# Layer 1's attention in a two-layer kernel: the first half's output banks are copied ahead of the second half's first tile, the exponentials' sums get two places, and the next image's normalisation is laid around that seam

## The chip, the cores and the metric

The kernel runs on one core of one Trainium2 chip. The time is the device time of one execution, in microseconds (us); a run of the whole program processes all eight images. Lower is better.

## The reference

For each of 8 images of 512 channels and 32 x 32 = 1024 positions, in float32:

```python
# layer 0: group norm (32 groups), 8-head attention (64 channels a head), projection, residual
xn = group_norm(x, norm_w, norm_b)
q, k, v = split(einsum('bchw,oc->bohw', xn, qkv_w))          # per head: 64 x 1024 each
attn = softmax(einsum('bct,bcs->bts', q * scale, k * scale))  # 1024 x 1024
h = einsum('bts,bcs->bct', attn, v)
x = einsum('bchw,oc->bohw', h, proj_w) + proj_b + x
# layer 1: attention with one head whose queries and keys are the same 64-channel projection
q = k = Wq @ x + bq                                           # 64 x 1024
v = Wv @ x + bv                                               # 512 x 1024
out = gamma * (v @ softmax(q.T @ k).T) + x
```

## The kernel before

**Numbers.** Each operand of a product is split into a high part (fp32r) and a low part (the rest), and a product is the sum of high x high, high x low and low x high, so 2 or 3 matmuls of 128 x 128 weights and 512 columns each. High parts are written by the scalar engine, low parts mostly by the vector engine (`value - high`).

**Engines and their order.** The program is written engine by engine. Each engine runs its instructions in the order of its own Python loop; a wait on a semaphore holds everything behind it on that engine. The order is by hand, with small tables at the top of the file that say in which step of a loop a piece of work stands.

**Layer 1's attention** works on halves of the queries (n = 0, 1; 512 each) and, in each, on 8 tiles of 128 keys: 16 steps, i = 8 n + j. TensorE in step i (L1405 on): scores of tile i+1 (`scores1`, two matmuls, L1187 and L1188) into one half of bank pair s0; `pv_hi1`, the value products with the exponentials' high part, 8 matmuls (L1383, L1384), for the four output blocks in the order 2, 3, 0, 1 (`OUT_ORDER`); and `pv_lo1` of the tile before, 4 matmuls (L1393), which step 0 of a half lacks. Behind the last tile of a half its own `pv_lo1` follows at once. Blocks 2 and 3 accumulate in banks m0 and m1 ("misc"), 0 and 1 in the two banks of "acc".

Scalar engine in step i: the high part of tile i's exponentials `eh` (L622, from `exp1_high`), then the full exponentials in place in PSUM (L625). Vector engine in step i: the full exponentials are added into `e_sum` (L1039 for j = 0, L1042 else; `add_exponentials`), and the low part `el` is made (L912; `exp_lo`), which frees the tile's half of s0 (`t1_drained`). `scores1(i)` waits until tile i-2 is free, so in step 9 of TensorE the scores of tile 10 wait for the low part of tile 8.

**The seam.** With tile 7 the first half's outputs are complete. The second half's first value products overwrite the same four banks, so these have to be copied out: the misc banks by the vector engine to `hl_f` (L1058), the acc banks by the scalar engine to `hh_f` (`copy_outputs`, L732), both placed in step 8. On the vector engine they stand behind tile 8's sum and low part, on the scalar engine behind tile 8's exponentials. The sum of a half's exponentials is split into high (`sum_high_part`, scalar, L736) and low (`sum_low_part`, vector, L1046) and summed over the keys by TensorE with a matrix of ones (`denominators1`, L1401 and L1403; for n = 0 in step 9). As `e_sum` has one place, half of `hf`, L1039 of the second half waits for the first half's `sum_low_part`. The first half's denominators are inverted in step 10 (L1061, 3.35 us), and its four outputs scaled in steps 11 to 14 (L1028), then added to the residual by GpSimd (L577).

**The next image's normalisation** runs inside this attention, except in the last image: statistics in steps 0 to 2, group mean and variance in steps 4 and 5 (with a power on GpSimd, L539), and then for each of four channel blocks k of 128: `norm_y` on the vector engine (L816), `norm_hi` on the scalar engine (L595), which waits for it, and `norm_lo` on the vector engine (L822), which waits for `norm_hi`. The steps stand in the tables:

```python
NORM_Y = {6: (0, 1), 7: (2, 3)}
NORM_HI = {6: (0,), 7: (1, 2), 8: (3,)}
NORM_LO = {7: (0,), 10: (1,), 11: (2,), 12: (3,)}
```

Within a step they stand behind all that is named above. The next image's first projections wait for all four `norm_lo`.

Of the kernel before, what the change touches and what calls it, by code (L numbers as in the profile page):

```python
# [7 lines left out]
B, C, N = 8, 512, 1024  # L8
P = 128
KT = C // P  # L10
ST = N // P

QT = ST // 2
HEADS = 8
D = C // HEADS
HALF = 512
NH = N // HALF
# [4 lines left out]
F32 = mybir.dt.float32  # L22
F32R = mybir.dt.float32r
ALU = mybir.AluOpType
# [25 lines left out]

STATS_AT = {0: (0, 1, 2), 1: (3, 4, 5), 2: (6, 7)}
MEAN_AT, VAR_AT = 3, 4
NORM_Y = {6: (0, 1), 7: (2, 3)}
NORM_HI = {6: (0,), 7: (1, 2), 8: (3,)}
NORM_LO = {7: (0,), 10: (1,), 11: (2,), 12: (3,)}
RESIDUAL_AT = {1: (0, 1), 2: (2, 3)}
DENOMINATORS_AT = ST + 1
INVERT1_AT = ST + 2
# [141 lines left out]
def attention_kernel(nc, x, wqk, wv, wv1, wp, wq1, pb, norm_w, norm_b, bv1, bq1, gamma, group, ident, out):  # L200
    with ExitStack() as ctx:
        def sb(name, shape, dt=F32):
            return ctx.enter_context(nc.sbuf_tensor(name, shape, dt))
# [14 lines left out]
        with ExitStack() as shared:  # L218
            hh_f, hl_f = (shared.enter_context(nc.sbuf_tensor(n, [P, N], F32)) for n in ("hh_f", "hl_f"))
            wv_f = shared.enter_context(nc.sbuf_tensor("wv_f", [P, 2, KT, C], F32))  # L220
            vl_f = shared.enter_context(nc.sbuf_tensor("vl_f", v_shape, F32))
            x_in = shared.enter_context(nc.sbuf_tensor("x_in", [P, KT, N], F32))
        hh_0 = sb("hh", [P, N], F32R)
        hl_0 = sb("hl", [P, N], F32R)
        w_v = sb("w_v", [P, 2, KT, C], F32R)
        vl = sb("vl", v_shape, F32R)
        x_r = sb("x_r", [P, KT, N], F32R)
        vh = sb("vh", v_shape, F32R)
        x_mid = sb("x_mid", [P, KT, N])
        xh = sb("xh", [P, KT, N], F32R)  # L230
# [3 lines left out]
        w_qk = [sb(f"w_qk{i}", [P, 2, KT, P], F32R) for i in range(2)]  # L234
        k_hl = [sb(f"k_hl{i}", [P, N], F32R)[:] for i in range(2)]
        q_hh = [sb(f"q_hh{i}", [P, N], F32R)[:] for i in range(2)]
        q_lm = [sb(f"q_lm{i}", [P, N], F32R)[:] for i in range(2)]
        k_h1 = [sb(f"k_h1{i}", [P, N], F32R) for i in range(2)]
        eh = [sb(f"eh{i}", [P, N], F32R) for i in range(2)]
        el = [sb(f"el{i}", [P, N], F32R) for i in range(2)]  # L240
# [46 lines left out]
        def half(n):  # L287
            return slice(n * HALF, (n + 1) * HALF)
# [4 lines left out]
        def misc(pair):  # L293

            return bank["misc"][:, half(MISC.index(pair))]
# [43 lines left out]

        e_sum = hf[:, half(0)]
        sum_high = [eh[n][:, half(1)] for n in range(NH)]
        sum_low = [el[n][:, half(1)] for n in range(NH)]

# [239 lines left out]
        def _(act):  # L585
# [71 lines left out]
            def image(b, last):  # L657
# [72 lines left out]
                def copy_outputs():  # L730
                    act.wait_ge(pv_done, 1 + b * TILES + (HEADS + 1) * ST)
                    nc.scalar.activation(hh_f[:], bank["acc"][:], ACT.Copy).then_inc(drained["acc"], 1)  # L732

                def sum_high_part(n):
                    act.wait_ge(e_summed, (b * NH + n) * ST + ST)
                    nc.scalar.activation(sum_high[n], e_sum, ACT.Copy).then_inc(sum_hi, 1)  # L736

                def copy_denominators():
                    wait_filled(b, ("den", 1))
# [2 lines left out]
                for i in range(NH * ST):  # L742
                    if i:
                        exp1_high(i)
                    exp_full(bank["s0"][:, half(i % 2)], 1.0)
                    for k in RESIDUAL_AT.get(i, ()):
                        act.wait_ge(mid_lo, (b + 1) * NH * KT)
                        nc.scalar.activation(
                            x_mid[:, k, :], x_mid[:, k, :], ACT.Identity, bias=gb_c[:, k : k + 1]
                        ).then_inc(residual, 1)  # L750
                    if i == ST - 1:
                        sum_high_part(0)
                    if i == ST:
                        copy_outputs()
                    if not last:
                        for k in NORM_HI.get(i, ()):
                            norm_hi_part(b + 1, k)
# [10 lines left out]
        def _(dve):  # L768
# [61 lines left out]
            def drain(ins, what, pair=None):  # L830
                ins.then_inc(drained[pair or pair_of(what)], 1)
# [69 lines left out]
            def image(b, last):  # L901
# [130 lines left out]
                def add_exponentials(i):  # L1032
                    n, j = divmod(i, ST)
                    part = bank["s0"][:, half(i % 2)]
                    dve.wait_ge(e_full, (b * (HEADS + NH) + HEADS) * ST + i + 1)
                    if j == 0:
                        if n:
                            dve.wait_ge(sum_lo, b * NH + n)
                        nc.vector.tensor_copy(e_sum, part).then_inc(e_summed, 1)  # L1039
                    else:  # L1040
                        dve.wait_ge(e_summed, (b * NH + n) * ST + j)
                        nc.vector.tensor_tensor(e_sum, part, e_sum, ALU.add).then_inc(e_summed, 1)  # L1042

                def sum_low_part(n):
                    dve.wait_ge(sum_hi, b * NH + n + 1)
                    nc.vector.tensor_tensor(  # L1046
                        sum_low[n], e_sum, sum_high[n].bitcast(F32), ALU.subtract
                    ).then_inc(sum_lo, 1)

                for i in range(NH * ST):  # L1050
                    add_exponentials(i)
                    exp_lo(HEADS * ST + i, t1_drained, bank["s0"][:, half(i % 2)], HALF)
                    if i == ST - 1:
                        sum_low_part(0)
                    if i == ST:
                        for pair in MISC:
                            wait_filled(b, ("o", 0), pair)
                            drain(nc.vector.tensor_copy(hl_f[:, half(MISC.index(pair))], misc(pair)), ("o", 0), pair)  # L1058
                    if i == INVERT1_AT:
                        wait_filled(b, ("den", 0))  # L1060
                        drain(nc.vector.reciprocal(hf[:, half(1)], den), ("den", 0))  # L1061
                        dve.wait_ge(drained["s1"], use(b, ("den", 0), done=1))
                        for pair in MISC:
                            dve.wait_ge(drained[pair], use(b, ("o", 0), pair, done=1))
                        dve.wait_ge(drained["acc"], use(b, ("o", 0), "acc", done=1))
                    if i in OUTPUT_AT:
                        scale_output(0, OUT_ORDER[OUTPUT_AT[i]]).then_inc(o_scaled, 1)
                    if not last:
                        if i == min(STATS_AT):
                            dve.wait_ge(x_loaded, (b + 2) * 16)  # L1070
                        for k in STATS_AT.get(i, ()):
                            last_stats = statistics(k)
                        if i == max(STATS_AT):
                            channel_moments(link, last_stats)
                        if i == MEAN_AT + 1:
                            group_mean(b + 1, link)
                        if i == VAR_AT + 1:
                            group_variance(b + 1, link)
                        for k in NORM_Y.get(i, ()):
                            norm_y(k)  # L1080
                        for k in NORM_LO.get(i, ()):
                            norm_lo_part(b + 1, k)
# [391 lines left out]
```

## Time and profile before

| | |
|---|---|
| median of 3 runs | 2969.67 us (2969.5 to 2970.27) |
| the profiled execution | 2970.17 us |
| its span, first to last instruction | 2968.2 us |
| TensorE busy (matmuls) | 2885.2 us, 97% |
| vector engine busy | 2208.2 us, 74% |
| scalar engine busy | 1736.3 us, 58% |
| GpSimd busy | 410.4 us, 14% |
| mean granted TensorE clock | 0.995 |

The profile is of one execution. PE is TensorE's matmul stream, PEld its weight loads, DVE the vector engine, ACT the scalar engine, POOL GpSimd. L12 is line 12 of the kernel. A row of a timeline has the start in us from the start of the span, the duration in us, the engine, the line, the operation, output <- inputs, how many instructions are merged in it, and in brackets the engine's idle time before it with what ended it. Matmuls are pipelined, so a duration is longer than the distance to the next start. The granted clock is a share of full speed: 1.00 is 2.4 GHz, 0.5 is 1.2 GHz.

### The profile page before, as it was taken

What the parts mean: (1) busy time and instruction counts of PE and PEld (TensorE: products, weight loads), DVE (VectorE), ACT (ScalarE), POOL (GpSimd) and SP (SyncE); (2) the same over time, 40 slices, a digit from 0 to 9 for tenths busy, and PEclk for the clock granted to TensorE, in tenths of its full rate; (3) what the DMA queues carried; (4) which work ended last, traced back from release to release, by engine and by line L of the source; (5) the groups of instructions that cost most, each with busy time, mean ns of one, the idle gap of its engine ahead of it and who ended that gap; (6) DMA issues with size and microseconds to landing.
All of it is one profiled execution on the core that took longest, in us unless ns stands there. A gap on an engine that the chain in (4) does not pass through costs nothing.

```text
span 2968.2 us, 32664 instructions
## 1 busy us (share of the span) xinstructions
PE 2885.2 (97%) x12160; PEld 2342.1 (79%) x12160; DVE 2208.2 (74%) x3054; ACT 1736.3 (58%) x2171; POOL 410.4 (14%) x253
## 2 busy tenths in 40 slices
PE   5999999999999999999999999999999999999997
PEld 4887778887888878887788887888878888788886
DVE  5777777777777767777777777777777777777775
ACT  3777437764377643776447764477644775457653
POOL 2012010120111201111011110111110111101111
PEclk9999999999999999999999999999999999999999
DMA  8111211111121111211112121121201212112110
GB/s 300 60 47 51 71 50 58 47 51 71 50 68 40 49 70 50 75 33 56 63 50 75 40 75 36 61 68 40 79 35 54 68 40 79 43 47 76 29 40 29
DMA packets 88285, 179.96 MB, mean 61 GB/s; under 512 B 42560, under 2 KB 42816, under 8 KB 84672
## 3 DMA queue, kind: packets, MB, share of 16 engines
q1 hardware_dynamic: 88128, 177.88, 18.4%
q8 instruction: 97, 1.59, 0.2%
q14 instruction: 60, 0.49, 0.0%
HBM read 131.47 MB, written 28.02 MB: 54 GB/s over the span
## 4 chain that ended last, share of the span: by engine, by line
PE 88%; DVE 6%; issue 3%; ACT 2%; DMA 1%; POOL 0%; SPq 0%; POOLq 0%; DVEq 0%; ACTq 0%
PE ps_s L1187 9%; PE ps_s L1188 9%; PE ps_misc L1181 8%; PE ps_acc L1238 7%; PE ps_acc L1239 7%; PE ps_acc L1249 7%; PE ps_misc L1130 6%; PE ps_misc L1132 6%; PE ps_misc L1131 5%; PE ps_s L1131 4%; PE ps_s L1130 4%; PE ps_s L1132 4%; DVE el L912 3%; PE ps_misc L1383 2%; PE ps_misc L1384 2%
## 5 line engine op out<-in xcount | busy, mean ns | idle before, releaser
L622 ACT ACTIVATE eh<-ps_s 128x1024 fp32r<-128x1024 f32 (+1 forms) x640 | 601.3, 940 | 651.1 <-PE ps_s L1188 649.3
L865 DVE TENSOR_REDUCE mx_half<-ps_misc 128x1 f32<-128x512 f32 x960 | 653.2, 685 | 298.3 <-PE ps_misc L1181 290.5
L912 DVE TENSOR_TENSOR el<-ps_s,eh 128x1024 fp32r<-128x1024 f32 (+1 forms) x640 | 709.8, 1109 | 110.3 <-ACT ps_s L625 69.6
L625 ACT ACTIVATE ps_s<-ps_s 128x1024 f32<-128x1024 f32 (+1 forms) x640 | 597.5, 934 | 0.0
L1238 PE MATMUL ps_acc<-eh,vh 128*128 128x512 f32 x1024 | 404.7, 395 | 2.4 <-ACT hf L661 1.5
L1239 PE MATMUL ps_acc<-eh,vl 128*128 128x512 f32 x1024 | 403.5, 394 | 0.0
L1187 PE MATMUL ps_s<-q_hh,k_hl 128*128 128x512 f32 x896 | 360.6, 402 | 5.7 <-DVE el L912 2.5
L1188 PE MATMUL ps_s<-q_lm,k_h 65*128 65x512 f32 x896 | 355.6, 397 | 0.0
L1249 PE MATMUL ps_acc<-el,vh 128*128 128x512 f32 x1024 | 308.8, 392 | 0.1
L1181 PE MATMUL ps_misc<-k_hl,q_hh 128*128 128x512 f32 x704 | 286.5, 420 | 1.4 <-DVE mx_half L865 1.4
L1181 PEld LDWEIGHTS ps_misc<-k_hl,q_hh 128*128 128x128 f32 x704 | 213.2, 309 | 52.6 <-issue 21.9
L607 ACT ACTIVATE vh<-ps_s 128x512 fp32r<-128x512 f32 x128 | 76.5, 598 | 282.1 <-PE ps_s L1132 282.1
L1130 PE MATMUL ps_misc<-xh,w_qk 128*128 128x512 f32 x576 | 228.1, 396 | 11.1 <-DVE xl L822 9.4
L1249 PEld LDWEIGHTS ps_acc<-el,vh 128*128 128x128 f32 x1024 | 191.6, 188 | 46.8 <-DVE el L912 2.3
L1239 PEld LDWEIGHTS ps_acc<-eh,vl 128*128 128x128 f32 x1024 | 193.0, 188 | 44.7
L1132 PE MATMUL ps_misc<-xh,w_qk 128*128 128x512 f32 x576 | 227.9, 396 | 0.0
L1131 PE MATMUL ps_misc<-xl,w_qk 128*128 128x512 f32 x576 | 225.6, 392 | 0.0
L1238 PEld LDWEIGHTS ps_acc<-eh,vh 128*128 128x128 f32 x1024 | 194.4, 190 | 32.8 <-ACT hf L661 4.9
L1187 PEld LDWEIGHTS ps_s<-q_hh,k_hl 128*128 128x128 f32 x896 | 170.7, 190 | 48.8 <-DVE el L912 18.4
L1131 PE MATMUL ps_s<-w_v,xh 128*128 128x512 f32 x512 | 200.4, 391 | 0.0
L1130 PE MATMUL ps_s<-w_v,xh 128*128 128x512 f32 x512 | 200.2, 391 | 0.0
L1132 PE MATMUL ps_s<-w_v,xl 128*128 128x512 f32 x512 | 199.8, 390 | 0.0
(162 smaller groups left out, 4650.2 us busy)
## 6 DMA issues: line engine op xcount, KB each, us to landing
w_qk<-qk_hl SPq DMA_DIRECT2D x70, 512.0 KB, 3.6
w_v<-v_hl SPq DMA_DIRECT2D x22, 1024.0 KB, 6.8
x_in<-in_x SPq DMA_DIRECT2D x8, 2048.0 KB, 8.9
x_mid<-in_x SPq DMA_DIRECT2D x8, 2048.0 KB, 8.5
out<-x_mid SPq DMA_DIRECT2D x16, 1024.0 KB, 4.6
k_h<-k_hl SPq DMA_DIRECT2D x48, 256.0 KB, 3.0
x_r<-rden_row SPq DMA_DIRECT2D x32, 256.0 KB, 3.4
w_v<-v_hl SPq DMA_DIRECT2D x16, 512.0 KB, 5.5
```

The source lines that it names most:

```text
L622: nc.scalar.activation(eh[i % 2][:, 0:width], src, ACT.Exp, scale=scale).then_inc(e_hi, 1)
L865: drain(nc.vector.reduce_max(mx_half[h % 2][:, t, n : n + 1], misc(pair), AX_X), what)
L912: nc.vector.tensor_tensor(el[i % 2][:, 0:width], src, eh[i % 2][:, 0:width].bitcast(F32), ALU.subtract).then_inc(emptied, 1)
L1130: nc.tensor.matmul(ps, w_high, m_high, start=start, stop=False)
L1131: nc.tensor.matmul(ps, w_high, m_low, start=False, stop=False)
L1132: return nc.tensor.matmul(ps, w_low, m_high, start=False, stop=stop)
L1181: last = nc.tensor.matmul(ps, q_hh[s][:, queries], k_hl[s][:, half(n)], start=True, stop=True)
L1187: nc.tensor.matmul(ps, k_hl[s][:, keys], q_hh[s][:, half(n)], start=True, stop=False)
L1188: return nc.tensor.matmul(ps, k_h1[h % 2][0 : D + 1, keys], q_lm[s][0 : D + 1, half(n)], start=False, stop=True)
L1238: nc.tensor.matmul(bank["acc"][:, half(n)], head_v(vh, h, key), moving, start=key == 0, stop=False)
L1239: last = nc.tensor.matmul(bank["acc"][:, half(n)], head_v(vl, h, key), moving, start=False, stop=False)
L1249: last = nc.tensor.matmul(bank["acc"][:, half(n)], head_v(vh, h, key), el[i % 2][:, half(a)], start=False, stop=key == ST - 1,)
```

## The change

- `NORM_Y`, `NORM_HI` and `NORM_LO` get other steps.
- The vector engine's two copies (L1058) move ahead of `add_exponentials(8)` and `exp_lo(8)`.
- `sum_high_part(0)` and `sum_low_part(0)` move from step 7 to step 8; on the scalar engine it stands behind `copy_outputs`, on the vector engine behind tile 8's low part.
- `e_sum` becomes two places, one for each half. They lie in `ql_f`, a float32 name for the memory of `q_lm[1]`, which layer 0's heads 1, 4 and 7 use. The wait of the second half's first sum on `sum_lo` goes.

```diff
-NORM_Y = {6: (0, 1), 7: (2, 3)}
-NORM_HI = {6: (0,), 7: (1, 2), 8: (3,)}
-NORM_LO = {7: (0,), 10: (1,), 11: (2,), 12: (3,)}
+NORM_Y = {5: (0,), 6: (1, 2), 9: (3,)}
+NORM_HI = {6: (0,), 7: (1,), 9: (2,), 10: (3,)}
+NORM_LO = {9: (0,), 11: (1,), 12: (2,), 13: (3,)}
...
+            ql_f = shared.enter_context(nc.sbuf_tensor("ql_f", [P, N], F32))
...
+        q_lm_1 = sb("q_lm1", [P, N], F32R)
...
-        q_lm = [sb(f"q_lm{i}", [P, N], F32R)[:] for i in range(2)]
+        q_lm = [sb("q_lm0", [P, N], F32R)[:], q_lm_1[:]]
...
-        e_sum = hf[:, half(0)]
+        e_sum = [ql_f[:, half(n)] for n in range(NH)]
...
-                    if i == ST - 1:
-                        sum_high_part(0)
                     if i == ST:
                         copy_outputs()
+                        sum_high_part(0)
...
                     if j == 0:
-                        if n:
-                            dve.wait_ge(sum_lo, b * NH + n)
-                        nc.vector.tensor_copy(e_sum, part).then_inc(e_summed, 1)
+                        nc.vector.tensor_copy(e_sum[n], part).then_inc(e_summed, 1)
...
                 for i in range(NH * ST):
-                    add_exponentials(i)
-                    exp_lo(HEADS * ST + i, t1_drained, bank["s0"][:, half(i % 2)], HALF)
-                    if i == ST - 1:
-                        sum_low_part(0)
                     if i == ST:
                         for pair in MISC:
                             wait_filled(b, ("o", 0), pair)
                             drain(nc.vector.tensor_copy(hl_f[:, half(MISC.index(pair))], misc(pair)), ("o", 0), pair)
+                    add_exponentials(i)
+                    exp_lo(HEADS * ST + i, t1_drained, bank["s0"][:, half(i % 2)], HALF)
+                    if i == ST:
+                        sum_low_part(0)
```

## Rows read from the trace of the kernel before

**Rows 1.** The page, part 1: busy time, share of the span, instructions.

```profile
PE 2885.2 (97%) x12160; PEld 2342.1 (79%) x12160; DVE 2208.2 (74%) x3054; ACT 1736.3 (58%) x2171; POOL 410.4 (14%) x253
```

**Rows 2.** Waits of TensorE: waited for, us in total, times, longest.

```profile
PE ps_misc L1383 <- DVE hl_f L1058: 21.0, 8, 3.0
```

**Rows 3.** Timeline of TensorE, seam of the first image: start, duration, engine, line, operation.

```profile
369.15 0.39 PE L1187 MATMUL ps_s<-q_hh,k_hl 128*128 128x512 f32 x1
...
372.74 0.47 PE L1383 MATMUL ps_misc<-eh,vh 128*128 128x512 f32 x1 [2.98 <-DVE hl_f L1058]
...
380.00 0.39 PE L1187 MATMUL ps_s<-q_hh,k_hl 128*128 128x512 f32 x1
```

**Rows 4.** Stretches: length, busy of PE, PEld, DVE, ACT, POOL; PE clock, DMA.

```profile
374.00:377.50 3.50, 3.50 (x10) 2.68 (x10) 0.96 (x3) 1.09 (x2) 0.00 (x0) 0.51 0.00 0
...
376.00:730.00 354.00, 352.17 (x1489) 286.16 (x1489) 266.60 (x369) 207.58 (x259) 49.22 (x28) 1.00 0.18 58
...
1466.00:1480.00 14.00, 11.02 (x48) 8.58 (x47) 10.68 (x13) 7.70 (x12) 0.00 (x0) 1.00 0.00 1
```

**Rows 5.** Timeline of TensorE, seams of the fourth, seventh and last image.

```profile
1467.49 0.39 PE L1187 MATMUL ps_s<-q_hh,k_hl 128*128 128x512 f32 x1
...
1476.75 0.39 PE L1187 MATMUL ps_s<-q_hh,k_hl 128*128 128x512 f32 x1
...
2562.28 0.39 PE L1187 MATMUL ps_s<-q_hh,k_hl 128*128 128x512 f32 x1
...
2572.84 0.39 PE L1187 MATMUL ps_s<-q_hh,k_hl 128*128 128x512 f32 x1
...
2927.02 0.39 PE L1187 MATMUL ps_s<-q_hh,k_hl 128*128 128x512 f32 x1
...
2933.46 0.39 PE L1187 MATMUL ps_s<-q_hh,k_hl 128*128 128x512 f32 x1
```

**Rows 6.** Timeline of the vector engine ahead of the first seam.

```profile
360.53 0.16 DVE L812 TENSOR_TENSOR gm<-gm,cols 128x4 f32<-128x4 f32 x1 [1.12 <-POOL gm L539]
...
362.11 0.69 DVE L912 TENSOR_TENSOR el<-ps_s,eh 128x512 fp32r<-128x512 f32 x1 [0.69 <-PE ps_acc L1393]
362.72 1.53 DVE L816 TENSOR_SCALAR x_in<-x_in,gm 128x1024 f32<-128x1024 f32 x2
...
369.16 1.28 DVE L822 SCALAR_TENSOR_TENSOR xl<-x_in,cols,xh 128x1024 fp32r<-128x1024 f32 x1
...
371.92 1.28 DVE L1058 COPY hl_f<-ps_misc 128x512 f32<-128x512 f32 x2
```

**Rows 7.** Timeline of TensorE and the scalar engine around the first and last seam.

```profile
363.56 1.15 ACT L595 ACTIVATE xh<-x_in,cols 128x1024 fp32r<-128x1024 f32 x1 [3.20 <-DVE x_in L816]
...
369.62 0.57 ACT L622 ACTIVATE eh<-ps_s 128x512 fp32r<-128x512 f32 x1
...
368.24 0.62 PE L1393 MATMUL ps_misc<-el,vh 128*128 128x512 f32 x2
...
368.69 0.62 PE L1393 MATMUL ps_acc<-el,vh 128*128 128x512 f32 x2
...
2927.22 1.02 ACT L732 ACTIVATE hh_f<-ps_acc 128x1024 f32<-128x1024 f32 x1 [2.56 <-PE ps_acc L1393]
```

**Rows 8.** Timeline of the vector engine and TensorE, first image, second half.

```profile
380.41 3.35 DVE L1061 RECIPROCAL hf<-ps_s 128x512 f32<-128x512 f32 x1
383.80 1.28 DVE L822 SCALAR_TENSOR_TENSOR xl<-x_in,cols,xh 128x1024 fp32r<-128x1024 f32 x1
...
389.91 1.28 DVE L822 SCALAR_TENSOR_TENSOR xl<-x_in,cols,xh 128x1024 fp32r<-128x1024 f32 x1
...
386.45 0.40 PE L1187 MATMUL ps_s<-q_hh,k_hl 128*128 128x512 f32 x1
```

**Rows 9.** Timeline of GpSimd, first image.

```profile
390.07 2.28 POOL L577 TENSOR_TENSOR x_mid<-hl_f,x_mid 128x512 f32<-128x512 f32 x1 [0.78 <-DVE hl_f L1028]
393.13 1.29 POOL L577 TENSOR_TENSOR x_mid<-hh_f,x_mid 128x512 f32<-128x512 f32 x1 [0.78 <-DVE hh_f L1028]
```

## What the change was predicted to do

> **What bounds the kernel now.** I read the page first: TensorE is busy for 97% of the span and every other engine for 74% or less [rows 1]. An edit to the vector or scalar engine is therefore worth only what it takes out of TensorE's own gaps. So the next view is the table of TensorE's waits. Outside the start of the program it holds one item of size: the first value product of layer 1's second half (L1383) waits for L1058, the vector engine's copies of the two "misc" banks, 8 times, 21.0 us in all, at most 3.0 [rows 2].
>
> Third comes the timeline at that place, which I call the seam. I measure it from the scores of tile 9 (first L1187) to the scores of tile 11. Between those two starts stand 26 matmuls (2 scores, 8 products with the high parts, 2 scores, 8 + 4 products, 2 for the denominators), so all of the loss shows in one difference. In the first image it is 380.00 - 369.15 = 10.85 us, with one idle stretch of 2.98 [rows 3]. What should 26 matmuls take? From the scores of tile 11 to those of tile 13 there are 28 in 386.45 - 380.00 = 6.45 us, 0.230 each [rows 3, 8], so 26 take 5.99. The seam loses 4.9 us, which is more than its idle stretch of 2.98. The reader should look at the granted clock: it is 0.51 from 374.0 to 377.5, in the work just behind the idle stretch, which is the 1.2 GHz level [rows 4]. The fourth image has the same idle time but a clock of 1.00 throughout [rows 4], and its seam is 1476.75 - 1467.49 = 9.26 [rows 5]. The last image has no next one to normalise, hardly waits, and its seam takes 2933.46 - 2927.02 = 6.44 [rows 5]. The seven seams ahead of it run from 10.85 in the first to 2572.84 - 2562.28 = 10.56 in the seventh, and add up to 73.65 us [first and seventh in rows 3, 5]. All eight are 80.09 us. Six of them hold a fall of the clock, and what they have above 9.26 is 8.83 us: that is the price of the falls.
>
> **Why the copies are late.** In the first image the products of tile 7 that end the first half start at 368.24 (the two misc banks) and 368.69 (the two acc banks) [rows 7]. The misc banks are thus full at 368.86, but the copies start at 371.92 [rows 6]. Ahead of them in the vector engine's queue stand the norm_lo of channel block 0 (L822, 369.16), then the sum and the low part of tile 8. Those two need tile 8's exponentials, and the scalar engine is late with them: it had waited 3.20 us for the normalised block 0 at 363.56 [rows 7], since that block is made at 362.72 only, after tile 6 [rows 6], and so tile 8's high part begins at 369.62 [rows 7]. It is one chain: normalisation, scalar queue, tile 8, copies, TensorE.
>
> **The change, part by part.** I lay the new order on the first image's clock times.
>
> *NORM_Y of block 0 moves from step 6 to step 5.* The factor it needs is written at 360.53 + 0.16 [rows 6]. The block takes half of the pair's 1.53 us, 0.77, and ends at 361.5. The low part of tile 6 starts at 362.11 after 0.69 us of idle time, for which a product of TensorE had to end [rows 6]; tile 6's sum (start to start 0.61, as L912 to L816 in rows 6) slides from 360.7 to 361.5 and is through at 362.1. Cost: nothing, covered by that idle time; uncovered it would be 0.77 us of vector time. The scalar engine gets block 0 at 361.5 instead of 363.5, so its wait of 3.20 shrinks to about 1.2 and tile 7's and tile 8's exponentials no longer stand behind it. With norm_hi of 1.15 [rows 7] for blocks 0 and 1, tile 8's high part starts when its scores are there, near 365.7 instead of 369.6.
>
> *NORM_Y 1 and 2 in step 6, 3 in step 9; NORM_LO 0 in step 9.* In the first half the vector queue loses one NORM_Y (0.77), the norm_lo (1.28) and the first sum's low part (0.69). It is then through with tile 7 near 366.0, and stands idle until the misc banks are full. That idle time, 2.7 us, is the cover for everything ahead of the copies.
>
> *Copies first.* They are released by the products of 368.24. The earliest start is the end of the first, 368.63 (half of the pair's time), the latest 368.86 + 0.1. I take 368.7, since the copies wait for one bank each. At 0.61 apart and 0.68 long, they free the banks at 369.4 and 370.0. TensorE would want them at 369.61 and 370.07, right behind the scores of tile 9. The first is in time; the second may be late by 0.1.
>
> *The acc banks.* copy_outputs keeps its place in the scalar queue, but now nothing of step 8 is late ahead of it. In the last image it started at 2927.22 [rows 7], 0.04 behind its last product. Here that is 368.69 + 0.62 + 0.04 = 369.35, and with 1.01 [rows 7] the banks are free at 370.36. They are wanted at 369.61 + 4 x 0.23 = 370.53. In time.
>
> *Moved behind the copies: the sum and low part of tile 8, then the sum's low part.* The vector queue gives tile 8 free at 370.0 + 0.6 + 0.69 = 371.3. Who waits for it is the scores of tile 10, wanted at 369.61 + 8 x 0.23 = 371.45. This is the tightest place: a chain of four vector instructions against thirteen matmuls, 0.15 us to spare. sum_high_part(0) now stands behind copy_outputs and ahead of tile 9's exponentials. It ends at 370.9 and delays tile 9's high part to 371.5; TensorE wants that at 371.9.
>
> *Two places for the sums.* The wait on sum_lo ahead of L1039 goes, and the sums leave hf. The operation and its size are the same; what its new place in SBUF costs no row shows. The nearest are a low part and the copies of the same width, 0.69 and 0.64 us whichever tile they write [rows 6]; I take no difference, with 0.05 either way, and that would lie in idle time of the vector engine.
>
> *The second half.* It takes over 0.77 + 1.28 + 0.69 of vector work, 2.7 us per image. What decides is whether tile 11, behind the reciprocal of 3.35 [rows 8], is free for the scores of tile 13. Before, with the norm_lo of 383.80 still between the two, it was free at 383.80 + 1.2 + 0.61 + 0.69 = 386.3, and these scores started at 386.45 [rows 8], just unhindered. Now the queue from 368.7 is: 2 copies, tile 8 (two), the sum's low part, tile 9 (two), NORM_Y 0.77, norm_lo 1.2, tile 10 (two), reciprocal 3.4, tile 11 (two). That is 11 instructions at 0.61 and 5.4 for the others, 12.1 us, to which 0.1 comes for the wait on tile 9's exponentials: free at 380.9. The scores of tile 13 are due at 369.15 + 6.1 + 6.45 = 381.7. 0.8 us to spare, more than before; the norm_lo moved to steps 11, 12 and 13 each find 3.05 us of vector work in a TensorE step of 3.2. Cost zero.
>
> **The sum.** A seam can't be below 5.99, and the last image's old order, which still held a short wait, took 6.44. I take 6.1, nearer to the first, as only one bank is late and by 0.1. No DMA is moved. 8 x 6.1 = 48.8 against 80.09: 31.3 us gained, of which 8.8 are the clock and the rest the waits. Ends: 28.6 (6.44 each) and 32.2 (5.99 each). The profiled execution took 2970.17 us, 1.97 more than its span of 2968.2, and lies 0.5 above the median of 2969.67. 2970.17 - 31.3 = 2938.9, and 2937.5 to 2942 with the ends and that half microsecond.
>
> **Rivals.** *A, the clock falls anyway.* The idle stretches go, but TensorE still drops to its lower level at some seams. For it: the fourth image had the same idle time and no fall, so the two do not go strictly together. Against it: in the long stretches between the seams, where TensorE does not idle, the clock is 1.00 [rows 4]. Price: the 8.8 us stay, 2947.7.
>
> *B, the copies are only half early.* This is also the case that the change does not do what it says: the scalar or vector queue meets a wait that I have missed in steps 6 to 8 and the copies start over 1.5 us later than I say. TensorE then idles 1.5 us at seven seams, 10.5 us, with the clock kept or partly lost: 2949 to 2955, say 2951. Against it: the 2.7 us of cover.
>
> *C, the vector engine becomes the bound in the second half, and the kernel gets slower.* In steps 11 to 14 GpSimd adds the outputs (L577) from SBUF. One add takes 1.29 us alone and 2.28 beside a norm_lo [rows 9], and the change moves a third norm_lo beside an add. So far it is GpSimd that is held up: the norm_lo at 383.80 has no add beside it and takes 1.28, and the one at 389.91, beside an add, takes the same [rows 8]. Were it the vector engine, each of the four steps would take 3.05 + 1.3 = 4.35 against 3.2, 4.6 per image less the 0.8 to spare, and with a clock fall of about 1.5 behind the idle time 5.3, 37 us over seven images: 2938.9 + 37 = 2976. It decides from 31.3 / 7 = 4.5 us per image on.
>
> On this the Trainium skill (SBUF — State Buffer, Who interferes with whom) has a rule that speaks against the change: the vector engine and GpSimd share a port pair that whoever starts first locks for a whole instruction, so the other is blocked and not just slowed. By that rule the vector engine could as well be the one held; the two durations in rows 9 agree with the lock, with GpSimd losing.
>
> **Chances.** My forecast 0.86, A 0.05, B 0.05, C 0.03, and 0.01 for no change. The range takes in the ends of the sum and reaches up to A: 2936.5 to 2948. A difference of 0.2% (6 us) is about what can be told from no change. Faster by more 0.96, within it 0.01, slower 0.03.
>
> **What would show it.** In the changed profile: the wait of L1383 for the copies falls from 21.0 us to under 1.5; the granted clock is 1.00 behind each seam; from the scores of tile 9 to those of tile 11 it is 6.0 to 6.4 us; the vector engine idles about 2.7 us ahead of the copies; the scalar engine's first norm_hi waits about 1.2 instead of 3.2; the second half keeps its 3.20 us per step. I am wrong if TensorE waits for L912 of tile 8 or 11, for the scalar engine's copy of the acc banks or for tile 9's exponentials, or if the clock still falls.

## The result and the profile after

| | before | after |
|---|---|---|
| median, same chip | 2969.59 us (2969.44 to 2970.27, 4 runs) | 2938.32 us (2938.10 to 2938.62, 4 runs) |
| profiled execution | 2970.17 us | 2938.62 us |
| span | 2968.2 us | 2936.8 us |
| mean granted TensorE clock | 0.995 | 0.998 |
| eight seams, scores of tile 9 to scores of tile 11 | 80.09 us | 48.37 us |

The ratio is 0.9894 with a 95% interval of 0.9877 to 0.9911: 31.3 us faster, and 2938.9 was forecast. A fall, here and below, is a stretch behind an idle TensorE in which the granted clock is at its lower level.

First the page of the changed kernel, parts 1 and 4, to lay beside [rows 1]; then its table of TensorE's waits (waited for, us in total, times, longest), cut to the three largest.

```profile
PE 2875.6 (98%) x12160; PEld 2336.5 (80%) x12160; DVE 2205.8 (75%) x3054; ACT 1736.7 (59%) x2171; POOL 417.2 (14%) x253
...
PE 91%; DVE 5%; issue 2%; ACT 1%; DMA 0%; SPq 0%; POOL 0%; POOLq 0%; DVEq 0%; ACTq 0%
```

```profile
PE ps_s L1113 <- DVE mv L797: 21.0, 1, 21.0
PE ps_misc L1129 <- DVE xl L823: 9.4, 1, 9.4
PE ps_s L1186 <- DVE el L913: 2.5, 8, 0.3
```

The vector and scalar engines do the same work as before and TensorE is busy for less time (2875.6 us, 2885.2 before): busy time isn't work, since the slow matmuls behind the idle stretches counted in it. L1058's wait [rows 2] has no successor here; the copies are L1053 now, and nothing waits for them. What is left at the top of the table is the start of the program, and then L1186 for L913, which is tile 0 of layer 1's attention.

The first image's seam, TensorE and the vector engine together (answers to [rows 3, 6]). This image runs 0.47 us later than before (369.62 for 369.15), which has to be taken off when rows are compared.

```profile
361.20 0.81 DVE L817 TENSOR_SCALAR x_in<-x_in,gm 128x1024 f32<-128x1024 f32 x1
...
361.93 0.68 DVE L1041 TENSOR_TENSOR ql_f<-ps_s,ql_f 128x512 f32<-128x512 f32 x1
...
362.59 0.69 DVE L913 TENSOR_TENSOR el<-ps_s,eh 128x512 fp32r<-128x512 f32 x1
...
368.72 0.61 PE L1392 MATMUL ps_misc<-el,vh 128*128 128x512 f32 x2
...
369.14 1.29 DVE L1053 COPY hl_f<-ps_misc 128x512 f32<-128x512 f32 x2 [2.67 <-PE ps_misc L1392]
369.17 0.62 PE L1392 MATMUL ps_acc<-el,vh 128*128 128x512 f32 x2
...
369.62 0.39 PE L1186 MATMUL ps_s<-q_hh,k_hl 128*128 128x512 f32 x1
...
369.85 0.39 PE L1187 MATMUL ps_s<-q_lm,k_h 65*128 65x512 f32 x1
...
370.08 0.40 PE L1382 MATMUL ps_misc<-eh,vh 128*128 128x512 f32 x1
...
370.56 0.43 PE L1382 MATMUL ps_misc<-eh,vh 128*128 128x512 f32 x1
...
370.82 0.40 PE L1383 MATMUL ps_misc<-eh,vl 128*128 128x512 f32 x1
...
370.95 0.68 DVE L913 TENSOR_TENSOR el<-ps_s,eh 128x512 fp32r<-128x512 f32 x1
...
372.00 0.39 PE L1186 MATMUL ps_s<-q_hh,k_hl 128*128 128x512 f32 x1
...
375.72 0.39 PE L1186 MATMUL ps_s<-q_hh,k_hl 128*128 128x512 f32 x1
```

The reader is to see three things. The vector engine stands idle for 2.67 us and starts its copies (369.14) as soon as the first of the products of 368.72 is through. L1382 follows L1187 after 0.23 us, no bracket (idle time) behind it. And from 369.62 to 375.72 are 6.10 us with a clock of 1.00 all through. The other seven seams take 6.02 to 6.09.

The scalar engine ahead of it (to [rows 7]), and the stretches behind the first and last seam (to [rows 4]):

```profile
362.05 1.16 ACT L597 ACTIVATE xh<-x_in,cols 128x1024 fp32r<-128x1024 f32 x1 [1.22 <-DVE x_in L817]
...
366.18 0.60 ACT L624 ACTIVATE eh<-ps_s 128x512 fp32r<-128x512 f32 x1 [0.94 <-PE ps_s L1187]
...
369.82 1.03 ACT L734 ACTIVATE hh_f<-ps_acc 128x1024 f32<-128x1024 f32 x1 [2.56 <-PE ps_acc L1392]
```

```profile
372.00:378.00 6.00, 6.00 (x27) 4.87 (x26) 5.85 (x8) 4.62 (x7) 0.00 (x0) 1.00 0.00 0
...
2898.00:2904.00 6.00, 6.00 (x28) 4.88 (x27) 4.75 (x7) 2.93 (x6) 0.00 (x0) 1.00 0.00 0
```

The first norm_hi waits 1.22 us instead of 3.20, and tile 8's high part (366.18) waits for its own scores only. copy_outputs (369.82) is the one that waits now, for TensorE.

The second half, vector engine and TensorE, and GpSimd (to [rows 8, 9]):

```profile
376.70 3.35 DVE L1060 RECIPROCAL hf<-ps_s 128x512 f32<-128x512 f32 x1
...
380.69 0.68 DVE L913 TENSOR_TENSOR el<-ps_s,eh 128x512 fp32r<-128x512 f32 x1
...
382.18 0.39 PE L1186 MATMUL ps_s<-q_hh,k_hl 128*128 128x512 f32 x1
...
385.00 1.28 DVE L823 SCALAR_TENSOR_TENSOR xl<-x_in,cols,xh 128x1024 fp32r<-128x1024 f32 x1
...
388.05 1.28 DVE L823 SCALAR_TENSOR_TENSOR xl<-x_in,cols,xh 128x1024 fp32r<-128x1024 f32 x1
```

```profile
382.17 2.21 POOL L579 TENSOR_TENSOR x_mid<-hl_f,x_mid 128x512 f32<-128x512 f32 x1 [21.20 <-DVE hl_f L1029]
385.16 2.27 POOL L579 TENSOR_TENSOR x_mid<-hl_f,x_mid 128x512 f32<-128x512 f32 x1 [0.78 <-DVE hl_f L1029]
388.21 2.27 POOL L579 TENSOR_TENSOR x_mid<-hh_f,x_mid 128x512 f32<-128x512 f32 x1 [0.78 <-DVE hh_f L1029]
391.27 1.30 POOL L579 TENSOR_TENSOR x_mid<-hh_f,x_mid 128x512 f32<-128x512 f32 x1 [0.78 <-DVE hh_f L1029]
```

Tile 11 is free at 380.69 + 0.68 = 381.37, and the scores of tile 13 start at 382.18. Three of GpSimd's adds now stand beside a norm_lo and take 2.2 to 2.3 us, and the norm_lo still take 1.28; before it was two in an image.

### The profile page after: what moved, and what is told of

It reads as the page before. It is cut to its first block, busy times and chain, and to the rows that moved or that the text cites. A ratio compares the mean times of both kernels' runs of the same rounds, so it can differ in the third digit from the quotient of the medians.

```text
span 2936.8 us, 32656 instructions
## 1 busy us (share of the span) xinstructions
PE 2875.6 (98%) x12160; PEld 2336.5 (80%) x12160; DVE 2205.8 (75%) x3054; ACT 1736.7 (59%) x2171; POOL 417.2 (14%) x253
## 4 chain that ended last, share of the span: by engine, by line
PE 91%; DVE 5%; issue 2%; ACT 1%; DMA 0%; SPq 0%; POOL 0%; POOLq 0%; DVEq 0%; ACTq 0%
PE ps_s L1186 9%; PE ps_s L1187 9%; PE ps_misc L1180 8%; PE ps_acc L1237 7%; PE ps_acc L1238 7%; PE ps_acc L1248 7%; PE ps_misc L1129 6%; PE ps_misc L1131 6%; PE ps_misc L1130 6%; PE ps_s L1130 4%; PE ps_s L1129 4%; PE ps_s L1131 4%; DVE el L913 3%; PE ps_misc L1392 2%; PE ps_acc L1392 2%; PE ps_misc L1382 2%
## 5 line engine op out<-in xcount | busy, mean ns | idle before, releaser
L913 DVE TENSOR_TENSOR el<-ps_s,eh 128x1024 fp32r<-128x1024 f32 (+1 forms) x640 | 710.1, 1110 | 96.2 <-ACT ps_s L627 69.9
L1186 PE MATMUL ps_s<-q_hh,k_hl 128*128 128x512 f32 x896 | 359.9, 402 | 5.8 <-DVE el L913 2.5
L1187 PE MATMUL ps_s<-q_lm,k_h 65*128 65x512 f32 x896 | 354.9, 396 | 0.0
L1186 PEld LDWEIGHTS ps_s<-q_hh,k_hl 128*128 128x128 f32 x896 | 170.1, 190 | 48.0 <-DVE el L913 18.4
```

The costliest lines, as they stand in the source:

```text
L913: nc.vector.tensor_tensor(el[i % 2][:, 0:width], src, eh[i % 2][:, 0:width].bitcast(F32), ALU.subtract).then_inc(emptied, 1)
L1186: nc.tensor.matmul(ps, k_hl[s][:, keys], q_hh[s][:, half(n)], start=True, stop=False)
L1187: return nc.tensor.matmul(ps, k_h1[h % 2][0 : D + 1, keys], q_lm[s][0 : D + 1, half(n)], start=False, stop=True)
```

## The experiments

The kernels ran in four groups, each on one chip. The kernel before took 2974.3, 2972.1, 2970.0 and 2972.5 us there (medians), between 2967 and 2976 in single runs, so I compare the experiments with the changed kernel by their seams and their times. The changed kernel itself took 2938.32 us on the first chip and 2938.95 on another.

### Which part brings the gain

**The tables alone.** The kernel before with

```diff
-NORM_Y = {6: (0, 1), 7: (2, 3)}
-NORM_HI = {6: (0,), 7: (1, 2), 8: (3,)}
-NORM_LO = {7: (0,), 10: (1,), 11: (2,), 12: (3,)}
+NORM_Y = {5: (0,), 6: (1, 2), 9: (3,)}
+NORM_HI = {6: (0,), 7: (1,), 9: (2,), 10: (3,)}
+NORM_LO = {9: (0,), 11: (1,), 12: (2,), 13: (3,)}
```

> The kernel before with the three new tables alone; copies, sums and their wait as before. Theory (the chain that made the copies late starts at the scalar engine's wait for the first normalised block): tile 8's exponentials come near 366 and its low part waits only for the value products of tile 6, as in the last image of before, so each seam takes what that one took, 6.44 us, instead of 10.56 to 10.85: 8 x 6.44 = 51.5 against 80.09, 28.6 less than 2970.2, 2941.6 us; clock 1.00 behind every seam, L1058's wait about 1.5 us in total. Rival (the place of the copies in the vector queue is what counts): tile 8's sum and low part still hold the copies by 1.2 us in every image, TensorE idles about 1.2 us at each seam and the clock falls at some: 2948 to 2957 us.

Measured: 2942.24 us (2941.40 to 2942.59), ratio to the kernel before 0.9893 (0.9878 to 0.9908). Each seam takes 6.45 or 6.46, 51.62 together. The row of its waits:

```profile
PE ps_misc L1383 <- DVE hl_f L1058: 1.4, 8, 0.2
```

1.4 us where before had 21.0 [rows 2]. Of the 31.7 us that the seams gave up, 80.09 - 51.62 = 28.5 are had with three lines of table and the copies where they were. The theory's number stood to 0.6 us; the rival falls. The three lines move more than block 0, though, and no run moves that block alone: how the 28.5 us divide between the scalar engine's shorter wait and the work that left steps 7 and 8 on both engines is not shown.

**The order without the tables.** The changed kernel with the three tables of before (the diff above, reversed): the copies stand first, the sums have two places, and their split stands in step 8.

> The changed kernel with the three old tables: copies first, two places for the sums, old normalisation. Theory: norm_y 2 and 3 and norm_lo 0 still end only near 370.4 on the first image's clock times of before, so the copies free the first misc bank at 371.1 instead of 372.6; TensorE idles about 1.4 us at seven seams, and tile 9's exponentials stand behind the fourth norm_hi for another 0.3: 7.7 us a seam, 7 x 7.7 + 6.0 = 60 against 80.1, 2950 us with the clock kept, 2958 with all falls kept. Rival (order is what counts): below 2943 us. It also shows whether an idle stretch of 1.4 us lets the clock fall.

Measured: 2946.26 us (2945.76 to 2946.77), ratio 0.9907 (0.9890 to 0.9923). Seven seams of 7.08 to 7.11 and one of 6.08. Its vector engine ahead of the first seam, and TensorE's wait:

```profile
367.95 0.68 DVE L913 TENSOR_TENSOR el<-ps_s,eh 128x512 fp32r<-128x512 f32 x1
368.55 1.53 DVE L817 TENSOR_SCALAR x_in<-x_in,gm 128x1024 f32<-128x1024 f32 x2
369.99 1.28 DVE L823 SCALAR_TENSOR_TENSOR xl<-x_in,cols,xh 128x1024 fp32r<-128x1024 f32 x1
371.19 1.28 DVE L1053 COPY hl_f<-ps_misc 128x512 f32<-128x512 f32 x2
```

```profile
PE ps_misc L1382 <- DVE hl_f L1053: 4.4, 7, 0.6
```

The expectation of 7.7 a seam missed. The copies start 0.41 us behind the scores of tile 9 (370.78), not 1.25 as I had worked out: in this kernel the sum's low part has left step 7 too, which I had not taken off. From tile 7's low part to the norm_y behind it were 367.71 - 366.32 = 1.39 us before and are 368.55 - 367.95 = 0.60 here. Of these 0.79 us the instruction itself is 0.6, and the rest is its wait for the scalar engine's high part, which ended at 367.07 before. TensorE waits 0.62. That the copies stand behind two norm_y and a norm_lo is plain to see in the rows. So the two parts overlap: the order without the tables gives 80.09 - 55.74 = 24.4 us at the seams, the tables alone 28.5, both 31.7. Either takes away most of the idle stretch of 2.98 us and all the falls. On top of the tables the order is worth 3.3 us, and on top of the order the tables are worth 7.4.

**One place for the sums, split early.** The changed kernel with the split back in step 7:

```diff
-        e_sum = [ql_f[:, half(n)] for n in range(NH)]
+        e_sum = [ql_f[:, half(0)] for n in range(NH)]
...
+                    if i == ST - 1:
+                        sum_high_part(0)
                     if i == ST:
                         copy_outputs()
-                        sum_high_part(0)
...
                     if j == 0:
+                        if n:
+                            dve.wait_ge(sum_lo, b * NH + n)
...
-                    if i == ST:
+                    if i == ST - 1:
                         sum_low_part(0)
```

> The changed kernel with one place for the sums, their split back in step 7 of the scalar and the vector engine, and the wait on sum_lo back. Theory (in step 7 the vector engine has 2.67 us of idle time behind tile 7, and the scalar engine 0.94 ahead of tile 8's scores): the split hides there, 2938.3 us within 1 us, seams 6.0 to 6.1. Rival (two places are needed for the gain): the sum of tile 8 waits for the split, the scores of tile 10 come late by 0.6 us or more a seam, 2943 us or more.

Measured: 2938.12 us (2937.80 to 2938.78), seams of 5.99 to 6.09, 48.26 together. The second place for the sums brings nothing by itself: with the new tables and the copies first there is idle time on both engines in step 7, and the split fits in it.

**One place for the sums, split at the seam.** What the second place is for, if the split stays in step 8:

```diff
-        e_sum = [ql_f[:, half(n)] for n in range(NH)]
+        e_sum = [ql_f[:, half(0)] for n in range(NH)]
...
                             drain(nc.vector.tensor_copy(hl_f[:, half(MISC.index(pair))], misc(pair)), ("o", 0), pair)
+                    if i == ST:
+                        sum_low_part(0)
                     add_exponentials(i)
                     exp_lo(HEADS * ST + i, t1_drained, bank["s0"][:, half(i % 2)], HALF)
-                    if i == ST:
-                        sum_low_part(0)
```

(with the same wait on sum_lo as in the last).

> The changed kernel with one place for the sums, their split left in step 8, the low part now ahead of tile 8's sum, which must wait for it. Theory: the low part can't start before the scalar engine has copied the acc banks and written the high part (371.4 on the changed kernel's first image), so tile 8 is free near 373.3 and the scores of tile 10, due at 372.0, come 1.4 us late in each of 8 images: 11 us more, 2949.5 us with the clock kept, 2958 if an idle stretch of this length lets it fall at six seams. Rival (this wait is hidden, as the page shows the vector engine 75% busy): 2938.3 us.

Measured: 2951.75 us (2951.20 to 2952.24), all eight seams 7.73 to 7.75, with an idle stretch of 1.38 to 1.42 us ahead of the scores of tile 10, and a clock of 1.00 at each. The wait was sized right (1.4), its price was not: a seam costs 7.74 - 6.05 = 1.69 us more, 0.3 above the idle stretch that the profile shows. 0.17 of this is how the profile counts: the idle time begins at the end of the matmul before, 0.40 us behind its start, and the next start was due after 0.23. Another 0.11 is the restart: the matmul behind the wait is followed after 0.34 us instead of 0.23. The rows for the same thing in another kernel are below.

### How tight the two places are

The padding here and below is a vector instruction that nobody waits for and whose result is not used. It takes 0.60 us from start to start.

```diff
                             drain(nc.vector.tensor_copy(hl_f[:, half(MISC.index(pair))], misc(pair)), ("o", 0), pair)
+                        for d in range(1):
+                            nc.vector.bn_stats(stats[:, d // NH, d % NH, :], hf[:, half(0)])
```

> The changed kernel with one more vector instruction (512 wide, 0.60 us start to start, its result used by nothing) between the copies of the misc banks and tile 8's sum. It measures what is to spare in the chain copies, tile 8, scores of tile 10. By the changed kernel's first image tile 8 is free at 371.63 and the scores of tile 10 start at 372.00, so 0.37 us less a wake-up of 0.05 to 0.1 is to spare: the scores come 0.3 to 0.35 late in 8 images, 2941 us. If my forecast's 0.15 to spare holds: 0.45 late, 2942. If the chain isn't the tight place: 2938.3, unchanged.

Measured: 2940.62 us (2940.25 to 2941.59), seams of 6.43 to 6.49, 51.68 together. The scores of tiles 9 and 10 of the first image:

```profile
370.14 0.39 PE L1188 MATMUL ps_s<-q_hh,k_hl 128*128 128x512 f32 x1
...
372.79 0.50 PE L1188 MATMUL ps_s<-q_hh,k_hl 128*128 128x512 f32 x1
```

0.60 us put in, and a seam grew by (51.68 - 48.37) / 8 = 0.41. Not all of that is lateness, as 0.11 is again the slow restart (a matmul of 0.50 us). From the scores of tile 9 to those of tile 10 it is 2.65 us in each image, against 2.36 to 2.38 in the changed kernel, so the scores came 0.29 late and 0.31 us was to spare in the chain copies, tile 8, scores of tile 10. That is what this run's own expectation had (0.3 to 0.35 late); the forecast ahead of the change had 0.15 to spare.

The same line ahead of the reciprocal of step 10, once and, with range(4), four times:

```diff
                     if i == INVERT1_AT:
+                        for d in range(1):
+                            nc.vector.bn_stats(stats[:, d // NH, d % NH, :], hf[:, half(0)])
                         wait_filled(b, ("den", 0))
```

> The changed kernel with one such vector instruction (0.60 us) ahead of the reciprocal in step 10. My working gave tile 11 0.8 us ahead of the scores of tile 13, and the changed kernel's trace shows 381.37 against 382.18: no change, 2938.3 within 1 us. If the vector engine was already the bound of the second half: 8 x 0.6 = 5 us more, 2943.

> The changed kernel with four such vector instructions (2.4 us) ahead of the reciprocal in step 10. Theory: 0.8 us is to spare in seven images (0.7 to 1.3 us late in the last, which has no norm_lo), so TensorE loses 1.6 to 1.7 us a seam behind step 10 and nothing later, as each later step holds 3.05 us of vector work against 3.2: 7 x 1.65 + 1.1 = 12.7, 2951 us, clock 1.00. If more were to spare than the trace shows: below 2946; if later steps can't catch up: above 2956.

Measured: once 2937.59 us (2937.51 to 2938.39), no slower than without; four times 2952.16 us (2951.76 to 2952.43), with TensorE waiting up to 1.5 us for L913 and seams unchanged (48.21 together). The row of the first image:

```profile
384.28 0.50 PE L1188 MATMUL ps_s<-q_hh,k_hl 128*128 128x512 f32 x1 [1.52 <-DVE el L913]
```

From the scores of tile 11 (376.14) to this row are 8.14 us, 6.46 in the changed kernel: 2.4 us put in, 1.68 came out, so 0.7 us was to spare, 0.8 forecast. The bracket alone, 1.52, would have given 0.9. The loss over the changed kernel is 13.8 us, 1.7 an image, so it is paid once and not again in the later steps.

### What the clock's share is

Five such lines between the wait for the first misc bank and the copies bring the idle stretch back with nothing else of the old order:

```diff
                     if i == ST:
+                        wait_filled(b, ("o", 0), MISC[0])
+                        for d in range(5):
+                            nc.vector.bn_stats(stats[:, d // NH, d % NH, :], hf[:, half(0)])
                         for pair in MISC:
```

> The changed kernel with five such vector instructions (3.0 us) ahead of the copies of the misc banks, in all eight images: the wait comes back with no other part of the old order. Theory (the slow matmuls behind the old seam came from the idle stretch alone): TensorE idles about 2.7 us, a seam takes about 9.0 with the clock kept and 10.3 to 10.6 where it falls, and it falls at most of the seams; 8 x 9.0 = 72 against 48.4, 2962 us without a fall and 2971 with six falls. Rival (the falls had to do with the normalisation work or anything else in the old order): clock 1.00 everywhere, 2962 us.

Measured: 2972.64 us (2970.61 to 2975.38), ratio to the kernel before 1.0004 (0.9995 to 1.0014): the whole gain is gone. The first seam of this kernel, the padding, the copies and TensorE:

```profile
368.64 3.07 DVE L1053 BATCH_NORM_STATS2 stats<-hf 128x6 f32<-128x512 f32 x5 [2.67 <-PE ps_misc L1395]
...
369.12 0.39 PE L1189 MATMUL ps_s<-q_hh,k_hl 128*128 128x512 f32 x1
...
371.62 1.27 DVE L1056 COPY hl_f<-ps_misc 128x512 f32<-128x512 f32 x2
...
372.44 0.47 PE L1385 MATMUL ps_misc<-eh,vh 128*128 128x512 f32 x1 [2.71 <-DVE hl_f L1056]
...
372.75 0.40 PE L1386 MATMUL ps_misc<-eh,vl 128*128 128x512 f32 x1
```

And the first two seams as stretches, with the columns of [rows 4]:

```profile
369.12:378.09 8.97, 6.26 (x27) 4.73 (x26) 8.97 (x15) 5.82 (x8) 0.00 (x0) 1.00 0.00 0
732.84:743.34 10.50, 7.80 (x27) 5.89 (x26) 9.51 (x16) 5.72 (x8) 0.00 (x0) 0.84 0.00 0
```

TensorE idles 2.70 or 2.71 us at each. The first seam keeps the clock at 1.00 and takes 8.97; the other seven show 0.83 or 0.84 and take 10.31 to 10.54. 82.22 us together; 8 x 8.97 would be 71.8. The falls cost 10.5 of it. In the second seam the clock stands at 0.50 from 736.70 to 740.00. The rival (something else of the old order) falls: padding alone makes them.

Four lines instead of five:

> The changed kernel with four vector instructions (2.4 us) instead of five ahead of the copies of the misc banks. TensorE should idle about 2.1 us at each of eight seams; a seam takes 8.4 us with the clock kept: 8 x 2.4 = 19 us more, 2957 us. If the fall of the clock needs no longer stretch than this, some seams show 0.5 and the time comes to 2960 to 2969. In the kernel with the late one place for the sums, stretches of 1.4 us showed no fall in eight.

Measured: 2965.12 us (2961.38 to 2969.28), ratio 0.9981 (0.9971 to 0.9990). In its profile all eight seams idle 2.11 us. Five keep the clock and take 8.38 or 8.39, three don't and take 9.96 to 9.99. The second and third:

```profile
732.80:742.76 9.96, 7.85 (x27) 5.89 (x26) 8.89 (x15) 5.72 (x8) 0.00 (x0) 0.83 0.01 2
1097.43:1105.82 8.39, 6.28 (x27) 4.73 (x26) 8.39 (x14) 5.81 (x8) 0.00 (x0) 1.00 0.01 2
```

Counted over the profiles: 0 falls in 8 at idle stretches of 1.4 us, 3 in 8 at 2.1, 7 in 8 at 2.7, 6 in 7 at 3.0 (before). Each costs 1.3 to 1.6 us. There is one profile of each kernel, so these are counts of one execution. That the count changes from run to run is argued from the times: ten runs spread over 8 us here and over 5 us with five lines, four runs over 0.5 to 1.3 us in the kernels above whose seams show 1.00 throughout. The mean granted clock goes along with the time here, 0.996 in the fastest runs and 0.994 in the slowest. With five lines it can't be the whole account: only one of the eight seams was without a fall in the run of 2971.16 us, and the slowest took 4.2 us more.

### A version that beats both

The largest wait that comes back in each image of the changed kernel is that for tile 0 (2.5 us in all). Its exponentials' second half and its low part stand behind the split of the last value tile on both engines. They were brought ahead of it, first on the scalar engine, then on the vector engine in its loop over LAYER1 (both calls for tile 0 leave its loop over the tiles):

```diff
                     if what[0] == "s1":
                         exp1_high(0)
+                        exp_full(bank["s0"][:, half(0)], 1.0)
...
                     if i:
                         exp1_high(i)
-                    exp_full(bank["s0"][:, half(i % 2)], 1.0)
+                        exp_full(bank["s0"][:, half(i % 2)], 1.0)
...
+                    if what[0] == "s1":
+                        add_exponentials(0)
+                        exp_lo(HEADS * ST, t1_drained, bank["s0"][:, half(0)], HALF)
```

> The changed kernel with tile 0 of layer 1's attention brought forward: its full exponentials on the scalar engine and its sum and low part on the vector engine now stand ahead of the split of the last value tile, where its scores already are. In the changed kernel the scores of tile 2 wait 0.3 us for tile 0's low part in each image (L1186 for L913, 8 times, 2.5 us). Theory: that wait goes and with it the slower start behind it, 0.3 to 0.4 us an image, 2.5 to 3 us in all: 2935.5 us. Rival (the wait is taken by the next thing, the last value tile's low part or the statistics behind it): 2938.3 us.

Measured: 2933.63 us (2932.71 to 2934.69). More than expected, so it was run again beside the changed kernel on one chip:

> The changed kernel as it is, on the chip that also runs the next one, as the partner for its time: 2938.3 within 1 us, seams 6.0 to 6.1, clock 1.00 behind each. If its time hangs on the chip as that of the kernel before did (2969.6, 2974.3, 2972.1 and 2970.0 us on four occasions): more than 2 us away.

> The kernel with tile 0 brought forward, once more, beside the changed kernel. Its trace showed 360.16 us from image to image against 360.8 for the changed kernel, 0.65 less: 8 x 0.6 = 5 us below the changed kernel on the same chip. If part of the earlier 4.7 us was the chip: 2.5 to 3.8 us.

Measured: 2938.95 us (2937.93 to 2940.17), ratio 0.9883 (0.9866 to 0.9899), and 2933.81 us (2933.62 to 2934.19), ratio 0.9867 (0.9852 to 0.9881). The step is 5.1 us, twice the 2.5 that the table of waits shows. The rows say why. TensorE at tiles 0, 2 and 3 of the first image in the changed kernel, then in this one:

```profile
340.98 0.47 PE L1186 MATMUL ps_s<-q_hh,k_hl 128*128 128x512 f32 x1
...
345.67 0.50 PE L1186 MATMUL ps_s<-q_hh,k_hl 128*128 128x512 f32 x1 [0.32 <-DVE el L913]
346.01 0.40 PE L1187 MATMUL ps_s<-q_lm,k_h 65*128 65x512 f32 x1
...
348.99 0.39 PE L1186 MATMUL ps_s<-q_hh,k_hl 128*128 128x512 f32 x1
```

```profile
340.33 0.47 PE L1191 MATMUL ps_s<-q_hh,k_hl 128*128 128x512 f32 x1
...
344.55 0.39 PE L1191 MATMUL ps_s<-q_hh,k_hl 128*128 128x512 f32 x1
344.78 0.40 PE L1192 MATMUL ps_s<-q_lm,k_h 65*128 65x512 f32 x1
...
347.75 0.39 PE L1191 MATMUL ps_s<-q_hh,k_hl 128*128 128x512 f32 x1
```

From the scores of tile 0 to those of tile 2: 4.69 us, now 4.22; from there to those of tile 3: 3.32, now 3.20. That is 0.59 us an image for an idle stretch of 0.32. The first difference, 0.47, is the idle stretch and the 0.16 between the modelled end of a matmul (0.39) and the next start (0.23). The second, 0.12, is the restart: the matmul behind the wait is 0.50 us long instead of 0.39 and the next follows after 0.34 instead of 0.23. Over eight images this is 4.7 of the 5.1 us; the rest is within the spread of the runs.

## Why the prediction held, point by point

*The chain that made the copies late.* Held in the main. The tables alone shorten the scalar engine's wait for block 0 and take work out of steps 7 and 8 on both engines, and give 28.5 us at the seams. The chain had one more link than the prediction names. Directly ahead of tile 8's high part (369.62) stood the norm_hi of block 2, which itself had waited for step 7's norm_y (before):

```profile
368.56 1.16 ACT L595 ACTIVATE xh<-x_in,cols 128x1024 fp32r<-128x1024 f32 x1 [0.44 <-DVE x_in L816]
```

The tables move that one too, to step 9.

*NORM_Y 0 hidden in step 5.* Held: tile 6's low part follows its sum without idle time, and TensorE doesn't wait for it. The block takes 0.81 us by itself, not half of the pair's 1.53. *Cover of 2.7 us ahead of the copies.* 2.67.

*Copies first.* Forecast for 368.7 on the old clock times, 369.17 here; they start at 369.14. That the second bank would be 0.1 late is not to be seen: no bracket stands at its product, and the step between the two matmuls there is 0.26 us instead of 0.23. This term was too large, and it is why a seam takes 6.05 in the mean and not 6.1.

*The acc banks, in time.* 369.82 as forecast (369.35 + 0.47), no wait. *Tile 8 as the tightest place, 0.15 us to spare.* The tightest it is, but the padded run gives 0.31. *Tile 11 with 0.8 to spare.* 0.81 in the trace from tile 11 free to the scores of tile 13, of which the padded run leaves 0.7.

*Two places for the sums at no cost.* Held, and no gain either, which the forecast had not said: they are needed only because the split was moved to step 8.

*The sum.* 31.3 forecast. The seams give 31.7, the later start takes back 0.47 and 0.15 come from elsewhere: 31.4 of span, 2936.8 for 2968.2. That the medians agree with the forecast to 0.1 us is luck: the seams are 0.4 us shorter than forecast and the later start takes 0.5 back, and the kernel before varies by more from chip to chip. On the chip that ran both again the difference is 2972.53 - 2938.95 = 33.6 us.

*Rival A.* Fell: no idle stretch, no fall, in eight seams. The 8.8 us that I had put on the clock is confirmed as a kind of cost by the padded kernels, where 7 falls cost 10.5. *Rival B.* Fell; the order without the tables shows a milder form of it, 0.62 us of wait at seven seams. *Rival C.* Fell: a third add lies beside a norm_lo, GpSimd takes 2.27 us for it, the norm_lo 1.28. All 32 norm_lo of this profile take 1.28 us, so the vector engine was never the one held. The Trainium skill (SBUF — State Buffer, Who interferes with whom) has the two lock each other out by who comes first; in these rows the norm_lo comes first each time (385.00 before 385.16, 388.05 before 388.21), so they agree with the rule and don't show the other case.

What was mis-sized, in the expectations of the runs: the order without the tables (a term left in that had moved away), and twice the price of a wait, which I had taken as its idle stretch alone.

## What to carry to other kernels

Follow a wait back through the queues until you reach work that has slack and only stands in the wrong step: here three lines of table bought 28.5 of 31.7 us, and the edits that looked like the heart of the change were worth 3.3 on top of them, though 24.4 without them. Parts that remove the same wait don't add up, so each is to be measured alone and with the rest. Price a gap of TensorE by the distance between two starts around it and not by the idle time in the brackets, as a gap cost 0.2 to 0.4 us more than it showed at full clock (a seam grew by 0.40 for 0.18, 1.04 for 0.62, 1.69 for 1.39, 2.34 for 2.11), and one of 2.1 us or more cost another 1.3 to 1.6 where the clock fell. And measure what is to spare with padding ahead of the place in doubt, by starts here too: three such runs told that the seam has 0.3 us left and the second half 0.7.

## What the runs showed of the hardware

Behind an idle stretch of TensorE the granted clock fell to its 1.2 GHz level in some cases and not in others with the same stretch to 0.01 us: 3 of 8 at 2.11 us, 7 of 8 at 2.70, in kernels that differ by one vector instruction, and none in 8 at 1.4. Ten runs of the kernel with 2.11 us spread over 8 us and ten of the one with 2.70 over 5; four runs each of the kernels without a fall at their seams spread over 0.5 to 2.2 us. The kernel before, with six falls in its profile, has both: its four runs on the first chip lie within 0.8 us, and 13 runs on another are spread over 9.4. What in the chip makes the one fall and the next not was not tried and stays open.
